# Graph network with a nearest-neighbour search on one core: weights doubled ahead of the gathers, differences in halves, and a block's find moved ahead of a fold

## The chip, the cores and the metric

The kernel runs on one core of one Trainium2 chip. The metric is the device time of one execution in microseconds, lower is better; the time before is the median of three runs. Engines: PE is TensorE (PEld its weight loads), DVE is VectorE, ACT is ScalarE, POOL is GpSimd, SP is SyncE, which here only starts DMA transfers.

## What is computed

`x` is 8192 by 128, `adj` is a dense symmetric 8192 by 8192 matrix in f32. Cut to what matters:

```python
def lap(A, v):
    d = 1 / sqrt(A.sum(-1))
    return d[:, None] * (A @ (d[:, None] * v))
z = leaky_relu(lap(adj, x) @ W1 + b1, 0.1)
d2 = maximum(sq(z)[:, None] + sq(z)[None, :] - 2 * z @ z.T, 0)
S = exp(-sqrt(d2 + 1e-10) / 2)
S = where(rank of S in its row < 4, S, 0)      # the four nearest nodes of each node
out = layernorm(x + lap(S + adj, x) @ W2 + b2)
```

## The kernel before, in words

There are three stages, with nothing shared between them but their data. The first streams all of `adj` and makes z, the second (the **search**) finds for each of the 8192 nodes its four nearest, the third streams `adj` again with the new degrees and adds the neighbours. Every engine has its own instruction stream, written out by hand, which it runs strictly in order; the only coupling is by semaphores.

The search takes the nodes in 64 blocks b of 128. z lies transposed in SBUF, split in two f32r parts `z_hi` and `z_lo`. For a block:

- **POOL, `double(b, q)`, L1367 to 1370**: two small additions write 2·z of the block's 128 nodes to `zst`, the stationary operand of the block's products. There are two buffers, q = b mod 2, so `double(b + 2)` waits until PE is through with block b (`scores_done`).
- **PE, L653 to 674**: eight chunks cc of 1024 columns, each into a pair of PSUM banks, cc mod 4. A chunk has six f32r matmuls of 512 columns; an odd chunk has two more in bf16 (L672) that take off the norms. An even chunk is added onto norms that ACT has put into the banks before (`seed`). So a block has 56 matmuls: 6 for an even chunk, 8 for an odd one.
- **ACT, `rank(b, q)`, L847**: `begin_fours(b, q, 0)` copies chunk 0 from PSUM into the row `rows[q][:, 0]`; `seed(b, 4)` refills that pair; `square_diff` of an older block's second half; `seed(b, 6)`, which waits for the fold of chunk 2, whose banks it refills; `begin_fours(b, q, 1)` copies chunk 4; `seed(b + 1, 0)`; `square_diff(b - 2, q, 0)`; `seed(b + 1, 2)`.
- **DVE, `fold`, L1110 to 1120**: the maximum of a chunk in PSUM and the row: chunks 1, 2, 3 into the row that chunk 0 began, and 5, 6, 7 into the row that chunk 4 began. So each of 2048 places stands for four nodes. `best` (L1122, MAX8 over the 2048 places) needs all six folds, `find` (L1127, FIND_INDEX8) gives their places, `keep_pairs` (L1132) copies them to `gidx` for the gathers.
- **POOL, `gather_pairs`, L1372 to 1379**: four indirect DMAs, each fetching for 128 nodes one place's four candidates from z in HBM: 16 candidates per node into `zg[q]`. Then **`difference`**, L1381 to 1386: the node's own z is subtracted from all 16.
- **ACT, `square_diff`, L824**: 16 squares with a sum each, in two halves of eight. **DVE** then picks the four nearest of the 16 in four small steps, `negate`, `order`, `place`, `keep_nearest` (together `decide`).

What belongs to different blocks is interleaved. DVE's step `search(b)` (L1167) runs `best(b - 1)`, folds 1 and 2 of b, `negate(b - 3)`, `find(b - 1)`, `keep_pairs(b - 1)`, fold 3, `order(b - 3)`, fold 5, `place(b - 3)`, fold 6, `keep_nearest(b - 3)`, fold 7. POOL's loop (L1392) runs `gather_pairs(b)`, then `double(b + 2)`, then `difference(b)`. SP loads the block's own z (`load_zi`, L441) when `diff_done` shows that the buffer is free.

Behind block 63 a tail leads to the third stage: `find(63)`, `decide(61)`, `keep_pairs(63)`, the gathers and difference of block 63, its squares, `decide(63)`, then the weights S and the degrees, the scaling of x and a projection on PE (L694), on which the third stage's products wait. On ACT the tail begins with four conversions of `adj` tiles (`first_of_second`, L883), then the second half of block 61's squares (L888), then the squares of blocks 62 and 63. DVE converts three quarters (L1209, `second_of_second`) between `decide(62)` and `decide(63)`.

Of the kernel before, what the change touches and what calls it, by code (L numbers as in the profile page):

```python
# [29 lines left out]
P = 128  # L30
N = 8192
D = 128
NB = N // P
SB = 1024
NS = N // SB
# [5 lines left out]
TOPK = 4  # L41
# [69 lines left out]
def gnn_kernel(nc, at, an, xt, x, w12, b1, b2, out, q_dram, d_dram, z_dram):  # L111
    with ExitStack() as ctx:
# [154 lines left out]
        folded = sem("folded")  # L267
        pair_ready = sem("pair_ready")
        zi_sem = [sem(f"zi_sem{q}") for q in range(2)]
        zg_sem = [sem(f"zg_sem{q}") for q in range(2)]  # L270
        diff_done = sem("diff_done")
        diff_squared = sem("diff_squared")
        f_step = sem("f_step")
# [108 lines left out]
        def _(sp):  # L382
# [57 lines left out]

            def load_zi(b):  # L441
                if b > 1:
                    sp.wait_ge(diff_done, b - 1)
                sp.dma_start(zi[:, b % 2, :], nodes_of(b // BS)[:, b % BS, :]).then_inc(zi_sem[b % 2], 16)

            for b in range(2):
# [259 lines left out]
        def _(act):  # L706
# [115 lines left out]
                               ).then_inc(begun, 1)  # L822

            def square_diff(b, q, half):  # L824
                act.wait_ge(diff_done, b + 1)

                for c in range(2 * TOPK * half, 2 * TOPK * (half + 1)):
                    ins = act.activation(zg[q][:, c, :], zg[q][:, c, :], ACT.Square, accum_out=cand[q][:, c:c + 1])
                if half:
                    ins.then_inc(diff_squared, 1)  # L830
# [13 lines left out]
                act.activation(ps[:, pair:pair + 2, :].rearrange("p c i -> p (c i)"), norms[cc // 2], ACT.Copy  # L844
                               ).then_inc(seeded, 1)

            def rank(b, q, older=True, old=True, following=True):  # L847
                begin_fours(b, q, 0)
                seed(b, 4)
                if older:  # L850
                    square_diff(b - 3, 1 - q, 1)
                seed(b, 6)
                begin_fours(b, q, 1)
                if following:
                    seed(b + 1, 0)
                if old:
                    square_diff(b - 2, q, 0)
                if following:
                    seed(b + 1, 2)

# [4 lines left out]
            seed(0, 0)  # L865
            seed(0, 2)
            for b in range(2):
                rank(b, b, False, False)
            rank(2, 0, False)
            rank(3, 1)  # L870
            with act.Fori(2, NB // 2 - 1) as h:
                for q in range(2):
                    rank(h * 2 + q, q)
            rank(NB - 2, 0)
# [10 lines left out]

            for v in range(4):
                first_of_second(v)
            square_diff(NB - 3, 1, 1)  # L888
            for q in range(2):
                for half in range(2):  # L890
                    square_diff(NB - 2 + q, q, half)
# [64 lines left out]
        def _(dve):  # L956
# [210 lines left out]
            def search(b, q, later=True):  # L1167

                best(b - 1, 1 - q)
                fold(b, q, (1, 2))  # L1170
                if later:
                    negate(b - 3, 1 - q)
                find(b - 1, 1 - q)
                keep_pairs(b - 1, 1 - q)
                fold(b, q, (3,))
                if later:
                    order(b - 3)
                fold(b, q, (5,))
                if later:
                    place(b - 3)  # L1180
                fold(b, q, (6,))
                if later:
                    keep_nearest(b - 3)
                fold(b, q, (7,))
# [149 lines left out]
        @block.gpsimd  # L1334
        def _(pool):
            pool.memset(ident[:, :], 0.0).then_inc(const_step, 1)
            pool.memset(ones[:, :], 1.0).then_inc(const_step, 1)
            pool.memset(mhalf[:, :], -0.5).then_inc(const_step, 1)
            pool.memset(negsel[:, :], 0.0).then_inc(const_step, 1)


            pool.memset(mean[:, 0, :], -1.0 / P).then_inc(const_step, 1)
            pool.memset(mean[0:HP, 1, :], 0.0).then_inc(const_step, 1)
            pool.wait_ge(const_step, 6)
            pool.memset(mean[HP:P, 1, :], -1.0 / HP).then_inc(const_step, 1)
            pool.wait_ge(const_step, 7)
            pool.affine_select(out=ident[:, :], in_=ident[:, :], compare_op=ALU.not_equal, fill=1.0, base=0,
                               pattern=[[-1, P]], channel_multiplier=1).then_inc(neg_step, 1)
            for t, p0 in enumerate((0, 64, 96)):
                pool.wait_ge(neg_step, t + 1)  # L1350
                pool.memset(negsel[p0:p0 + 1, :], -1.0).then_inc(neg_step, 1)
            pool.wait_ge(neg_step, 4)

            for i in range(NS):
                cols = slice(i * BS, (i + 1) * BS)
                pool.wait_ge(rn_ready, i + 1)
                pool.tensor_tensor(dn[:, cols], rn[:, cols], mhalf[:, 0:BS], ALU.pow).then_inc(d_ready, 1)  # L1357

            for f in range(Z_POOL):
                cols = slice(f * SB, (f + 1) * SB)  # L1360
                pool.wait_ge(z_hi_ready, f + 1)
                pool.wait_ge(zt_done, f + 1)
                pool.wait_ge(zsq_ready, f + 1)
                pool.tensor_tensor(z_lo[:, cols], U[:, cols], z_hi[:, cols].bitcast(F32), ALU.subtract
                                   ).then_inc(z_lo_ready, 1)

            def double(b, q):  # L1367
                for t, v in enumerate((z_hi, z_lo)):
                    zb = v[:, bass.ds(b * P, P)].bitcast(F32)
                    pool.tensor_tensor(zst[:, q, t, :], zb, zb, ALU.add).then_inc(z_staged, 1)  # L1370

            def gather_pairs(b, q, ks):  # L1372
                for k in ks:
                    if k == 0:
                        pool.wait_ge(pair_ready, b * 2 + 2)
                        plain(pool)
                    pool.indirect_dma_start(zg[q][:, 4 * k:4 * k + 4, :].rearrange("p c d -> p (c d)"), None, z_dram,  # L1377
                                            bass.IndirectOffsetOnAxis(ap=gidx[:, q, k:k + 1], axis=0)
                                            ).then_inc(zg_sem[q], 16)

            def difference(b, q, n):  # L1381

                pool.wait_ge(zg_sem[q], n * (16 * TOPK))
                pool.wait_ge(zi_sem[q], n * 16)
                pool.tensor_tensor(zg[q], zg[q], zi[:, q:q + 1, :].to_broadcast([P, 4 * TOPK, D]), ALU.subtract
                                   ).then_inc(diff_done, 1)

            pool.wait_ge(z_lo_ready, 1)
            for q in range(2):
                double(q, q)  # L1390
            pool.wait_ge(z_lo_ready, NS)
            with pool.Fori(0, NB // 2 - 1) as g:  # L1392
                for q in range(2):
                    gather_pairs(g * 2 + q, q, range(TOPK))
                    pool.wait_ge(scores_done, g * (2 * NS) + NS * (q + 1))
                    double(g * 2 + (q + 2), q)
                    difference(g * 2 + q, q, g + 1)
            for q in range(2):
                gather_pairs(NB - 2 + q, q, range(TOPK))
                difference(NB - 2 + q, q, NB // 2)  # L1400


            def gather(blk):

                if blk > 3:
                    pool.wait_ge(gsum_ready, blk - 3)
                for k in range(TOPK):
                    pool.indirect_dma_start(G[blk % 4][:, k, :], None, q_dram,  # L1408
                                            bass.IndirectOffsetOnAxis(ap=topi[:, blk, k:k + 1], axis=0)
                                            ).then_inc(g_sem[blk % 4], 16)  # L1410

            def add_bias(i):
                pool.wait_ge(x_loaded, (i + 1) * 16)
                pool.tensor_tensor(xin, xin, b2b[:, :, :].to_broadcast([P, BS, D]), ALU.add).then_inc(base_step, 1)

            def add_neighbours(i):
                pool.wait_ge(gsum_ready, (i + 1) * BS)
                pool.wait_ge(base_step, 2 * i + 1)
                pool.tensor_tensor(xin, xin, gsum[:, i % 2, :, :], ALU.add).then_inc(base_step, 1)

            def root(i):
                pool.wait_ge(ln_step, i * LN_OPS + (LN_OPS - 1))
                pool.tensor_tensor(stat[:, 3, :], stat[:, 3, :], mhalf[:, 0:BS], ALU.pow).then_inc(rstd_ready, 1)

            pool.wait_ge(nodes_ready, 1)
            for j in range(NS):
                pool.wait_ge(q_stored[j], 16)
            for blk in range(NB):
                i, b = divmod(blk, BS)
                gather(blk)  # L1430
                if i and b == 2:
                    add_neighbours(i - 1)
                if b == 7:
                    add_bias(i)
                    if i:
                        root(i - 1)
            add_neighbours(NS - 1)
            root(NS - 1)
# [34 lines left out]
```

## Time and profile before

| | |
|---|---|
| runs, us | 2972.62 median (2970.69 to 2989.86, three runs) |
| the profiled execution's own time, us | 2968.17 |
| its span, us | 2966.3 |
| first stage, us from the start | 0 to about 1077 |
| search, PE's first to last product | 1077.9 to 2161.0 |
| tail to the third stage's first product | to 2217.9 |
| third stage | to 2966.3 |
| busy, share of the span | PE 87%, DVE 77%, ACT 59%, POOL 43% |
| mean granted TensorE clock | 0.927 |

A time in a row of the timeline is the start, from the start of the span, then the duration; the brackets say how long the engine had stood idle and what released it. A wait for several semaphores is put down to the one that came last.

### The profile page before, as it was taken

The page shows a single profiled execution, that of the slowest core. Times are in us where ns is not written, and L with a number is a line of the kernel's source. Part 1 is how long each engine was busy: PE and PEld are TensorE (multiplying, and loading weights), DVE is VectorE, ACT ScalarE, POOL GpSimd, SP SyncE. Part 2 cuts the span into 40 slices and gives each one's busy share as a digit, 9 for nine tenths or more (in the row PEclk, how much of TensorE's full clock was granted, in tenths as well). Part 3 has the DMA queues.
Part 4 walks back from the last instruction along what each step waited for, and adds up shares of the span by engine and source line. Part 5 has one row for each costly group of instructions (what it writes and reads, how often), then busy time and mean ns, then how long its engine had stood idle before and what let it go on. Part 6 is the DMA issues. An engine that isn't in the chain of part 4 may idle for free.

```text
span 2966.3 us, 31868 instructions
## 1 busy us (share of the span) xinstructions
PE 2572.6 (87%) x9616; PEld 1778.4 (60%) x9684; DVE 2297.9 (77%) x2026; ACT 1745.9 (59%) x3652; POOL 1265.8 (43%) x757
## 2 busy tenths in 40 slices
PE   2579899999998978888888888888849999999997
PEld 2234344456676656566565566565538877778876
DVE  6556646568998967777777777777769999999998
ACT  1333242144555756666666666666657887888886
POOL 0000000000000125555555555555538988888985
PEclk7789999999999989989998999898979999999999
DMA  9999999999998842222222222222249999999996
GB/s 404 421 422 422 421 421 421 406 384 403 400 380 335 318 179 61 68 66 61 74 61 60 74 61 65 69 61 62 73 151 384 392 401 396 400 401 405 408 401 257
DMA packets 165678, 789.95 MB, mean 266 GB/s; under 512 B 20369, under 2 KB 61522, under 8 KB 83026
## 3 DMA queue, kind: packets, MB, share of 16 engines
q1 hardware_dynamic: 128594, 700.66, 58.9%
q0 software_dynamic: 28672, 83.92, 9.6%
q10 hardware_dynamic: 8320, 4.19, 0.5%
q8 instruction: 51, 0.84, 0.1%
q14 instruction: 41, 0.34, 0.0%
HBM read 776.08 MB, written 12.62 MB: 266 GB/s over the span
## 4 chain that ended last, share of the span: by engine, by line
PE 42%; DMA 18%; DVE 14%; issue 12%; POOL 8%; ACT 5%; POOLq 0%; DVEq 0%; SPq 0%; ACTq 0%
PE ps L576 12%; PE ps L667 12%; DMA quarter<-at 9%; PE ps L530 9%; DMA quarter<-an 8%; PE ps L552 7%; DVE idx L1130 5%; DVE quarter_part L1209 4%; POOL zg L1377 3%; POOL ystage L1377 3%; POOL zst L1370 2%; ACT quarter_part L883 1%; PE ps L672 1%; DVE ring L1119 1%; DVE part L975 1%
## 5 line engine op out<-in xcount | busy, mean ns | idle before, releaser
L667 PE MATMUL ps<-z_hi,zst 128*128 128x512 f32 x2048 | 830.5, 474 | 150.6 <-POOL zst L1370 146.9
L1119 DVE TENSOR_TENSOR ring<-ps,ring 128x1024 f32<-128x1024 f32 x384 | 469.0, 1221 | 265.2 <-PE ps L672 253.9
L576 PE MATMUL ps<-quarter_part,q_hi 128*128 128x512 f32 x2048 | 635.7, 392 | 23.0 <-DVE quarter_part L1209 17.2
L1209 DVE TENSOR_TENSOR quarter_part<-quarter,quarter_part 128x2048 fp32r<-128x2048 f32 x256 | 597.1, 2373 | 30.3 <-ACT quarter_part L883 19.9
L530 PE MATMUL ps<-quarter,Y 128*128 128x512 f32 x1216 | 548.4, 613 | 44.5 <-DMA quarter<-at 41.0
L667 PEld LDWEIGHTS ps<-z_hi,zst 128*128 128x128 f32 x2048 | 431.6, 211 | 246.3 <-issue 165.0
L883 ACT ACTIVATE quarter_part<-quarter 128x2048 fp32r<-128x2048 f32 x256 | 490.3, 1919 | 143.3 <-DMA quarter<-at 115.2
L576 PEld LDWEIGHTS ps<-quarter_part,q_hi 128*128 128x128 f32 x2048 | 383.3, 188 | 110.5 <-issue 25.5
L530 PEld LDWEIGHTS ps<-quarter,Y 128*128 128x128 f32 x1216 | 237.9, 197 | 347.7 <-issue 343.7
L667 PE MATMUL ps<-z_lo,zst 128*128 128x512 f32 x1024 | 433.7, 424 | 0.0
L715 ACT ACTIVATE quarter<-quarter 128x1024 f32<-128x1024 f32 x168 | 176.0, 1048 | 405.4 <-DMA quarter<-an 405.2
L1357 POOL TENSOR_TENSOR dn<-rn,mhalf 128x8 f32<-128x8 f32 x8 | 20.9, 2616 | 890.8 <-DVE rn L997 793.6
L576 PE MATMUL ps<-quarter_part,q_lo 128*128 128x512 f32 x1024 | 399.9, 391 | 0.0
L821 ACT ACTIVATE ring<-ps 128x1024 f32<-128x1024 f32 x128 | 131.2, 1025 | 323.0 <-PE ps L667 323.0
L552 PE MATMUL ps<-quarter_part,y_parts 128*128 128x512 f32 x1248 | 300.4, 401 | 14.3 <-DVE quarter_part L1048 14.2
L1408 POOL DMA_INDIRECT diag<-q_dram,part x128 | 290.9, 2272 | 45.8 <-issue 36.6
L736 ACT ACTIVATE quarter_part<-quarter 128x2048 fp32r<-128x2048 f32 x104 | 199.0, 1916 | 176.4 <-DMA quarter<-at 130.0
L1408 POOL DMA_INDIRECT ystage<-q_dram,part x128 | 270.8, 2115 | 70.0 <-issue 36.5
L552 PEld LDWEIGHTS ps<-quarter_part,y_parts 128*128 128x128 f32 x1248 | 239.9, 193 | 70.3 <-issue 19.7
L1048 DVE TENSOR_TENSOR quarter_part<-quarter,quarter_part 128x2048 fp32r<-128x2048 f32 x104 | 234.0, 2286 | 32.2 <-ACT quarter_part L736 21.1
L667 PEld LDWEIGHTS ps<-z_lo,zst 128*128 128x128 f32 x1024 | 214.8, 210 | 40.8
L576 PEld LDWEIGHTS ps<-quarter_part,q_lo 128*128 128x128 f32 x1024 | 193.1, 189 | 40.9
(138 smaller groups left out, 3150.6 us busy)
## 6 DMA issues: line engine op xcount, KB each, us to landing
quarter<-at SPq DMA_DIRECT2D x528, 1024.0 KB, 9.0
quarter<-an SPq DMA_DIRECT2D x112, 1024.0 KB, 22.8
U<-xt SPq DMA_DIRECT2D x2, 2048.0 KB, 9.6
z_dram<-part ACTq DMA_DIRECT2D x8, 512.0 KB, 3.6
ztmp<-z_dram SPq DMA_DIRECT2D x64, 64.0 KB, 1.8
q_dram<-Y SPq DMA_DIRECT2D x8, 512.0 KB, 5.3
U<-x SPq DMA_DIRECT2D x8, 512.0 KB, 10.4
out<-ystage SPq DMA_DIRECT2D x8, 512.0 KB, 9.7
```

What stands on the lines that cost most here:

```text
L530: mm = pe.matmul(ps[:, pair + c, :], Y[:, col * BS + 2 * k + b, :], quarter[:, PLACES[4 * n + k], b, c * CH:(c + 1) * CH], start=(k + b == ...
L552: mm = pe.matmul(ps[:, pair + c, :], w, quarter_part[:, a, b, c * CH:(c + 1) * CH], start=(k + b + t == 0), stop=(k == 3 and b == 1 and t ...
L576: mm = pe.matmul(ps[:, pair + c, :], w[:, j * BS + 2 * k + b, :], quarter_part[:, a, b, c * CH:(c + 1) * CH], start=(j + k + b == 0 and a ...
L667: mm = pe.matmul(ps[:, pair + c, :], zst[:, q % 2, w, :], v[:, cols], start=(t == 0 and cc % 2 == 1), stop=(t == 2 and cc % 2 == 0), skip_ ...
L715: act.activation(quarter[:, place, b, :], quarter[:, place, b, :], ACT.Copy, accum_out=nat[:, row % 2, 2 * k + b, col - row - 1:col - row] ...
L736: act.activation(quarter_part[:, HI1[(u - 1) % len(HI1)], :, :], quarter[:, PLACES[4 * n + k], :, :], ACT.Copy).then_inc(hi_ready, 1)
L883: act.activation(quarter_part[:, HI2[v % len(HI2)], :, :], quarter[:, RAW2[v % len(RAW2)], :, :], ACT.Copy).then_inc(hi2_ready, 1)
L1048: dve.tensor_tensor(quarter_part[:, LO1[(u - 1) % len(LO1)], :, :], quarter[:, PLACES[4 * n + k], :, :], quarter_part[:, HI1[(u - 1) % len ...
L1119: dve.tensor_tensor(rows[q][:, g, :], ps[:, 2 * t:2 * t + 2, :].rearrange("p c i -> p (c i)"), rows[q][:, g, :], ALU.max).then_inc(folded, 1)
L1209: dve.tensor_tensor(quarter_part[:, LO2[v % len(LO2)], :, :], quarter[:, RAW2[v % len(RAW2)], :, :], quarter_part[:, HI2[v % len(HI2)], :, ...
L1377: pool.indirect_dma_start(zg[q][:, 4 * k:4 * k + 4, :].rearrange("p c d -> p (c d)"), None, z_dram, bass.IndirectOffsetOnAxis(ap=gidx[:, q ...
L1408: pool.indirect_dma_start(G[blk % 4][:, k, :], None, q_dram, bass.IndirectOffsetOnAxis(ap=topi[:, blk, k:k + 1], axis=0)).then_inc(g_sem[b ...
```

## The change

Four edits, all in the search:

1. POOL runs a new function `candidates(b, q, n)`: it waits for the squares of block b - 2 (`diff_squared`) and for PE's last chunk of block b, runs `double(b + 2)`, and only then `gather_pairs(b)` and `difference(b)`.
2. `difference` is two instructions of eight candidates each. Each half has its own gather semaphore, two gathers to a half, and its own count of `diff_done`. `load_zi` counts in halves.
3. ACT's `rank(b)` squares both halves of block b - 2: the first half behind `seed(b, 4)`, the second behind `seed(b + 1, 0)`. Before, the first of these places held the second half of block b - 3. The squares at L888 in the tail go away.
4. DVE's `search(b)` runs fold 1 alone ahead of `negate`, `find` and `keep_pairs`; fold 2 comes behind them, together with fold 3.

```diff
             def load_zi(b):
                 if b > 1:
-                    sp.wait_ge(diff_done, b - 1)
+                    sp.wait_ge(diff_done, 2 * (b - 1))
...
             def square_diff(b, q, half):
-                act.wait_ge(diff_done, b + 1)
-
+                act.wait_ge(diff_done, b * 2 + (half + 1))
...
-            def rank(b, q, older=True, old=True, following=True):
+            def rank(b, q, old=True, following=True):
                 begin_fours(b, q, 0)
                 seed(b, 4)
-                if older:
-                    square_diff(b - 3, 1 - q, 1)
+                if old:
+                    square_diff(b - 2, q, 0)
                 seed(b, 6)
                 begin_fours(b, q, 1)
                 if following:
                     seed(b + 1, 0)
                 if old:
-                    square_diff(b - 2, q, 0)
+                    square_diff(b - 2, q, 1)
                 if following:
                     seed(b + 1, 2)
...
-            square_diff(NB - 3, 1, 1)
             for q in range(2):
                 for half in range(2):
                     square_diff(NB - 2 + q, q, half)
...
             def search(b, q, later=True):
                 best(b - 1, 1 - q)
-                fold(b, q, (1, 2))
+                fold(b, q, (1,))
                 if later:
                     negate(b - 3, 1 - q)
                 find(b - 1, 1 - q)
                 keep_pairs(b - 1, 1 - q)
-                fold(b, q, (3,))
+                fold(b, q, (2, 3))
...
-                                            ).then_inc(zg_sem[q], 16)
+                                            ).then_inc(zg_sem[q][k // 2], 16)
...
             def difference(b, q, n):
-                pool.wait_ge(zg_sem[q], n * (16 * TOPK))
                 pool.wait_ge(zi_sem[q], n * 16)
-                pool.tensor_tensor(zg[q], zg[q], zi[:, q:q + 1, :].to_broadcast([P, 4 * TOPK, D]), ALU.subtract
-                                   ).then_inc(diff_done, 1)
+                for half in range(2):
+                    c = slice(2 * TOPK * half, 2 * TOPK * (half + 1))
+                    pool.wait_ge(zg_sem[q][half], n * (8 * TOPK))
+                    pool.tensor_tensor(zg[q][:, c, :], zg[q][:, c, :],
+                                       zi[:, q:q + 1, :].to_broadcast([P, 2 * TOPK, D]), ALU.subtract
+                                       ).then_inc(diff_done, 1)
...
-            with pool.Fori(0, NB // 2 - 1) as g:
+            def candidates(b, q, n, old=True):
+
+                if old:
+                    pool.wait_ge(diff_squared, b - 1)
+                pool.wait_ge(scores_done, b * NS + NS)
+                double(b + 2, q)
+                gather_pairs(b, q, range(TOPK))
+                difference(b, q, n)
+
+            for q in range(2):
+                candidates(q, q, 1, False)
+            with pool.Fori(1, NB // 2 - 1) as g:
                 for q in range(2):
-                    gather_pairs(g * 2 + q, q, range(TOPK))
-                    pool.wait_ge(scores_done, g * (2 * NS) + NS * (q + 1))
-                    double(g * 2 + (q + 2), q)
-                    difference(g * 2 + q, q, g + 1)
+                    candidates(g * 2 + q, q, g + 1)
             for q in range(2):
+                pool.wait_ge(diff_squared, NB - 3 + q)
                 gather_pairs(NB - 2 + q, q, range(TOPK))
                 difference(NB - 2 + q, q, NB // 2)
```

## Rows read from the trace of the kernel before

**Rows 1.** Windows: engines' busy time (x instructions), granted clock, DMA share, GB/s; search.
```profile
1109.00:2145.00 1036.00, 894.01 (x3355) 619.47 (x3416) 759.27 (x1031) 662.81 (x2302) 557.31 (x425) 0.90 0.23 65
```

**Rows 2.** Waits, 1109 to 2145: us in total, times, longest.
```profile
PE ps L667 <- POOL zst L1370: 144.6, 61, 4.2
```

**Rows 3.** Chain that ended last, one block, in order of time.
```profile
1514.85 3.88 PE ps L667 x9
...
1522.60 2.30 DVE idx L1130
...
1526.18 0.97 POOL zg L1377
...
1531.80 3.91 PE ps L667 x9
```

**Rows 4.** Timeline of DVE, from fold 2 of block 62 to fold 7 of block 63.
```profile
2135.86 1.23 DVE L1119 TENSOR_TENSOR ring<-ps,ring 128x1024 f32<-128x1024 f32 x1 [0.16 <-PE ps L667]
...
2139.81 0.17 DVE L1137 COPY gidx<-idx 128x4 uint32<-128x4 uint32 x1
2139.96 1.23 DVE L1119 TENSOR_TENSOR ring<-ps,ring 128x1024 f32<-128x1024 f32 x1
...
2141.18 1.21 DVE L1119 TENSOR_TENSOR ring<-ps,ring 128x1024 f32<-128x1024 f32 x1
...
2142.51 1.22 DVE L1119 TENSOR_TENSOR ring<-ps,ring 128x1024 f32<-128x1024 f32 x1
...
2144.14 1.22 DVE L1119 TENSOR_TENSOR ring<-ps,ring 128x1024 f32<-128x1024 f32 x1 [0.26 <-PE ps L672]
2145.51 2.30 DVE L1125 MAX8 top<-ring 128x8 f32<-128x2048 f32 x1
...
2152.80 1.23 DVE L1119 TENSOR_TENSOR ring<-ps,ring 128x1024 f32<-128x1024 f32 x1 [0.16 <-PE ps L667]
...
2161.08 1.22 DVE L1119 TENSOR_TENSOR ring<-ps,ring 128x1024 f32<-128x1024 f32 x1 [0.29 <-PE ps L672]
```

**Rows 5.** Timeline of DVE, fold 7 of block 0 to fold 7 of block 1.
```profile
1092.71 1.23 DVE L1119 TENSOR_TENSOR ring<-ps,ring 128x1024 f32<-128x1024 f32 x1 [0.61 <-PE ps L672]
1094.08 2.30 DVE L1125 MAX8 top<-ring 128x8 f32<-128x2048 f32 x1
1096.29 2.46 DVE L1119 TENSOR_TENSOR ring<-ps,ring 128x1024 f32<-128x1024 f32 x2
...
1105.59 1.23 DVE L1119 TENSOR_TENSOR ring<-ps,ring 128x1024 f32<-128x1024 f32 x1 [0.61 <-PE ps L672]
```

**Rows 6.** Timeline of ACT: `seed(63, 6)` behind fold 2.
```profile
2154.06 1.03 ACT L844 ACTIVATE ps<-norm 128x1024 f32<-128x1024 f32 x1 [0.26 <-DVE ring L1119]
```

**Rows 7.** Timeline of POOL: the fourth gather and the difference of block 61.
```profile
2144.53 0.94 POOL L1377 DMA_INDIRECT zg<-z_dram,gidx  x1 [0.30 <-issue]
...
2148.46 4.61 POOL L1385 TENSOR_TENSOR zg<-zg,ztmp 128x2048 f32<-128x2048 f32 x1 [2.20 <-DMA zg<-z_dram,gidx]
```

**Rows 8.** One line's instructions: ns min/median/max, first and last start; first stage.
```profile
L1364 POOL TENSOR_TENSOR z_lo<-U,z_hi x6: 2362/2399/2855, 980.4 to 1058.8; 128x1024 fp32r<-128x1024 f32 x6
```

**Rows 9.** Windows, columns as in rows 1: a block's start; a third-stage pause.
```profile
1514.80:1518.00 3.20, 3.15 (x8) 2.51 (x8) 1.45 (x1) 0.11 (x1) 1.26 (x1) 0.50 0.31 93
...
2519.00:2523.00 4.00, 2.94 (x13) 2.16 (x12) 4.00 (x3) 1.92 (x2) 3.70 (x2) 1.00 0.99 401
```

**Rows 10.** Timeline of PE: the first matmuls behind the third-stage pause.
```profile
2520.89 0.70 PE L576 MATMUL ps<-quarter_part,q_hi 128*128 128x512 f32 x2 [1.06 <-DVE quarter_part L1209]
```

**Rows 11.** Timeline of DVE in the tail: `negate(61)` and `negate(63)`.
```profile
2170.76 0.17 DVE L1142 TENSOR_SCALAR ncand<-cands 128x16 f32<-128x16 f32 x1 [3.51 <-ACT zg L828]
...
2193.93 0.17 DVE L1142 TENSOR_SCALAR ncand<-cands 128x16 f32<-128x16 f32 x1 [10.48 <-ACT zg L828]
```

**Rows 12.** Timeline of POOL in the tail: fourth gather and difference of block 63.
```profile
2177.01 2.86 POOL L1377 DMA_INDIRECT zg<-z_dram,gidx  x1 [0.30 <-issue]
2184.59 4.49 POOL L1385 TENSOR_TENSOR zg<-zg,ztmp 128x2048 f32<-128x2048 f32 x1 [4.73 <-DMA zg<-z_dram,gidx]
```

More of the change, by code:

```diff
@@ L269, in gnn_kernel @@
         zi_sem = [sem(f"zi_sem{q}") for q in range(2)]
-        zg_sem = [sem(f"zg_sem{q}") for q in range(2)]
+        zg_sem = [[sem(f"zg_sem{q}{half}") for half in range(2)] for q in range(2)]
         diff_done = sem("diff_done")
@@ L867, in _ @@
             for b in range(2):
[L868 to L871, printed above, removed]
+                rank(b, b, False)
+            with act.Fori(1, NB // 2 - 1) as h:
                 for q in range(2):
```

## The prediction

> **What bounds the kernel now.** I read the windows by stage first. The search holds 1036 of the 2966 us, and nothing in it is full: PE is busy for 894 us at a granted clock of 0.90, DVE for 759, ACT for 663, POOL for 557, and the DMA share is 0.23 [rows 1]. So a loop of waits sets the pace, not an engine. The view of waits names it: PE stands 144.6 us in 61 stalls for `zst`, 2.37 us each [rows 2]. The chain of waits shows how it closes: PE starts a block (1514.85), DVE folds chunks 1 and 2 and runs the find of the block before (1522.60), POOL issues four gathers (from 1526.18) and doubles the weights behind them, and PE starts again (1531.80) [rows 3]. The doubling of block b + 2 has no need of the gathers of block b; it is behind them only because POOL runs in order.
>
> The pace is the distance from fold 7 of block 1 (1105.59, [rows 5]) to fold 7 of block 63 (2161.08, [rows 4]): 1055.49 us over 62 blocks, **17.02 us a block**. What PE needs by itself stands in the same trace: blocks 0 and 1 had their weights in time, and their fold 7s are 1105.59 - 1092.71 = **12.88 us** apart [rows 5], which is 0.230 us for each of 56 matmuls. The difference of 4.14 us is the stall of 2.37 and the clock: for 3.2 us behind each stall it is granted at 0.50 (1.2 GHz), with 8 matmuls in a time that holds 13.9 at 0.230 [rows 9], which costs 5.9 x 0.230 = 1.36 us; the rest is the restart of the pipeline.
>
> **The doubling goes first.** In the new order `double(b + 2)` waits for the last chunk of block b and for the squares of block b - 2, which ACT has in its list ahead of `seed(b + 1, 2)`. Queued behind it on POOL are the gathers of b, but their `gidx` comes only 7.5 us behind fold 7 of b (below), so the two additions fit in that wait. PE needs the weights a whole block after they are allowed. The 2.37 us, the 1.36 us of slow clock and the restart go away. What is late next has to be found by walking the loops.
>
> **DVE's own loop.** Count from the start of fold 7 of block b - 1. `best` starts 1.37 later (2145.51 - 2144.14, [rows 4]); fold 1 follows 2.21 later (1096.29 - 1094.08, [rows 5]), at 3.58. In the new order `negate`, `find` and `keep_pairs` stand between fold 1 and fold 2. They stood between folds 2 and 3 before, where start to start is 2139.96 - 2135.86 = 4.10 us [rows 4], so fold 2 starts at 7.68 and `gidx` is written at 3.58 + 3.95 = 7.5 (2139.81 - 2135.86, [rows 4]). Then fold 3 is 1.22 behind, fold 5 another 1.22, fold 6 1.33, fold 7 1.63, the last with a 0.26 us wait in it that mostly covers DVE's own small steps [rows 4]. Sum: 7.68 + 1.22 + 1.22 + 1.33 + 1.63 = 13.08 us. If nothing held DVE, it and not PE would set the pace at 13.1, and the order of the pieces would not matter.
>
> **What edit 4 adds.** It moves fold 2 behind the find by 4.10 - 1.22 = 2.9 us, and ACT waits for that fold. `seed(b, 6)` starts 1.26 behind the start of fold 2 (2154.06 - 2152.80, [rows 4, 6]): at 8.94. Queued behind it on ACT is `begin_fours(b, 1)`, without which DVE can't start fold 5. It is the same size and takes 1.03 us [rows 6]: 8.94 + 1.03 + 1.03 = 11.00, and with a signal of about 0.04 fold 5 starts at 11.04, where DVE alone would have been at 7.68 + 2.44 = 10.12. Then fold 6 at 12.37 and fold 7 at **14.00 us**. The loop runs fold 7, `best`, fold 1, `find`, fold 2, `seed` 6, `begin_fours` 1, folds 5, 6, 7. PE is not in it. With back-to-back ACT starts and a fold 7 without its wait, it comes down to 13.8; I take 13.95.
>
> **PE beside it.** Chunk 6 needs `seed(b, 6)`, done at 9.97. PE is through with the block before at about 13.4 - 13.95 = -0.6, and 42 matmuls bring it to chunk 6 at about 9.1, so it pauses some 1.0 us a block there, and that is the whole of 13.95 - 12.88. Chunks 6 and 7 are 14 matmuls, 3.2 us: chunk 7 is ready at 9.97 + 0.1 + 3.2 = 13.3 to 13.5, half a microsecond before DVE asks. Does the clock survive the pause? In the third stage a pause of 1.06 us is followed by two matmuls in 0.70 us, and the granted clock stays at 1.00, 2.4 GHz [rows 9, 10]. So I count nothing.
>
> The Trainium skill's page "TensorE: Matmul & The Clock Gate", in its section on psum-queue depth-cycling, describes kernels in which short idle times between groups of matmuls at each turn through the PSUM banks make the clock fall and return over and over. By that rule the new pause would be paid with a slow stretch in every block (second rival); by the row it costs nothing.
>
> **Differences in halves, squares moved.** POOL's fourth gather starts 4.72 us behind `gidx` (2144.53 - 2139.81, [rows 4, 7]), at about 12.2, and the first half can start at its end, 13.2. The price of a half stands between half of 4.61 and the whole of it [rows 7]; a subtraction of 128x1024, the size of a half, took 2.40 [rows 8], so I take 2.3 to 2.4. The fourth gather has landed 3.93 us behind its start (2148.46 - 2144.53, [rows 7]): second half from 16.1 to 18.5. This count starts at fold 7 of block b. ACT reaches the first half behind `seed(b + 2, 4)`, at about 3.5 us of the next count (chunk 0 copied by 2.5, the seed another 1.03), which is 13.95 + 3.5 = 17.4 here, against 15.6 when it is ready: 1.8 us of slack. Another 3 us could pass before `seed` 6 is late, because ACT idles there for fold 2 (8 squares take 2.4, half of the 4.85 below). So the halves bring nothing in the loop, and the squares stay hidden under ACT's waits. POOL has about 11 us of work in a block of 14. SP's `load_zi` waits for the same moment as before.
>
> **The tail** is a chain, and there the halves count. `negate(61)` waited 3.51 us for squares that stood behind four conversions on ACT [rows 11]; now they are done in block 63, and `keep_pairs(63)` and its gathers come 3.3 us sooner. The fourth gather took 7.58 us from start to difference, amid loads of `adj` that DVE's conversions release [rows 12], against 3.93 in the loop [rows 7]; started earlier it is ahead of them: up to 3.6. From there to `negate(63)` it was 2193.93 - 2184.59 = 9.34 us, of difference 4.49 and squares 4.85 [rows 11, 12]; with the first half of each done, half of it is left: 4.6. Sum 11.5, lower bound 7.9 if the gather stays slow; I take 11. DVE's three conversions end about 1 us before `negate(63)` would be ready, so they are just covered.
>
> **Sum.** 62 x (17.02 - 13.95) = 190.3, and 11 in the tail: 201.3 us. The profiled execution took 2968.17 us, and 2968.2 - 201.3 = 2766.9. It lies 4.4 below the median of the three runs, so on their scale **2771 us**. The first and third stages are untouched.
>
> **The rivals.**
> - *DVE's own pace.* The hold of fold 5 by ACT is smaller than I make it, and the loop runs at 13.08: 62 x 3.94 + 11 = 255, 2717 us. For it: DVE is within 0.9 of the bound. Against: ACT's order `seed` 6, `begin_fours` 1 is fixed, and both durations are in rows. Chance 0.10.
> - *The clock falls at the new pause.* Then chunks 6 and 7 take 3.2 + 1.36, chunk 7 is ready at 9.97 + 0.1 + 4.6 + 0.15 = 14.8, and the loop runs through PE: 62 x 2.2 + 11 = 147, 2825 us. For it: the clock fell at each pause of 2.37 [rows 2, 9]. Against: the row at 1.06 [rows 10]. 0.15.
> - *A half costs as much as a whole.* POOL would need 4.7 for the gathers, 9.2, 0.8 for the doubling and 0.3 of issue, 15.0 a block: 62 x 2.0 + 8 = 132, 2841 us. Against: [rows 8]. 0.04.
> - *The doubling is still late*, say because the squares it now waits for hold it. Only the earlier find counts, one fold and its wait, 1.38 us: 62 x 1.38 + 8 = 94, 2879 us. Against: these squares have a block of slack. 0.04.
> - *Slower.* PE, paused once in each block at a new place, gets the low clock for much longer. The block costs 12.88 + 0.197 for each slow matmul, so it passes 17.02 from 21 slow ones of 56, that is 9 us; at 1.2 GHz throughout, 23.9 us a block and 3400 us in all. Against: in the present trace the clock is back after 3.2 us, at a longer pause. 0.03.
>
> **How the numbers follow.** Forecast 0.62, rivals 0.10, 0.15, 0.04, 0.04, 0.03, and 0.02 for what I have not seen. The forecast's own range is 2755 to 2790 (13.8 to 14.2 a block, tail 8 to 12). To hold 0.8 the range takes in the fallen clock: 2745 to 2835. It leaves out DVE's own pace, the late doubling and the slower case. 1% is about what a measurement of this kernel can tell from no change: faster by more than that in every case but the last two, so faster 0.95, within 1% 0.02, slower 0.03.
>
> **What would show it.** No wait of PE for `zst`; in its place about 1 us a block for ACT's `seed` at chunk 6; DVE waiting about 0.9 us for ACT at fold 5 and nowhere else; fold 7 to fold 7 13.95; a granted clock near 1.00 over the search. DVE without a wait would mean the first rival; a stretch at 0.50 in each block the second; POOL without a wait for `gidx` the third. The forecast fails if any of ACT's first-half squares wait for POOL, since `seed` 6 stands right behind them.

## The result and the profile after

| | before | after |
|---|---|---|
| median, us | 2976.92 (4 runs) | 2898.52 (4 runs, 2890.94 to 2901.56) |
| profiled execution, us | 2968.17 | 2890.94 |
| ratio | | 0.9727, 95% interval 0.9687 to 0.9767 |

The change is faster by 2.7%. 2771 us was forecast, with 2745 to 2835 as the range; the time lies 64 us above it, so the prediction was wrong: the direction right, the gain 78 us where 201 were forecast.

First the windows of the search, with the columns of [rows 1].

```profile
1109.00:2145.00 1036.00, 875.21 (x3528) 614.54 (x3589) 917.96 (x1105) 687.81 (x2434) 593.91 (x504) 0.94 0.27 76
```

In the same stretch of time DVE's busy time rose from 759 to 918 us. The stretch now takes in the tail and a part of the third stage, which accounts for some of it, but a look at DVE by line shows something else. The waits of the search come next: us in total, times, longest.

```profile
PE ps L667 <- ACT ps L843: 122.3, 58, 3.0
...
DVE ring L1115 <- ACT ring L821: 40.9, 59, 0.7
```

PE's wait for `zst` [rows 2] is gone. In its place is the forecast pair: PE waits for ACT's `seed` of chunk 6, but 2.1 us each and not 1.0; DVE waits 0.7 us each for `begin_fours` 1, where 0.9 was forecast. The pace is read from the `best` of blocks 1 and 63 (timeline of DVE).

```profile
1105.69 2.29 DVE L1121 MAX8 top<-ring 128x8 f32<-128x2048 f32 x1
...
2092.44 2.29 DVE L1121 MAX8 top<-ring 128x8 f32<-128x2048 f32 x1
```

That is 986.75 / 62 = **15.92 us a block**, against 17.02 before and 13.95 forecast. The blocks are not alike. From one `best` to the next, the first are 13.81, 14.20 and 13.97 us for blocks 2 to 4, as forecast, then nearly all are 15.9 to 16.2, and two more stand at 13.9 and one at 15.1. Here are two neighbouring blocks, from the last steps of the one to the last steps of the other (timelines of DVE, then of POOL).

```profile
1145.86 0.16 DVE L1153 COPY part<-stat 128x4 f32 x1
1145.93 0.16 DVE L1154 COPY part<-stat 128x4 uint32 x1
1146.30 1.22 DVE L1115 TENSOR_TENSOR ring<-ps,ring 128x1024 f32<-128x1024 f32 x1 [0.21 <-DVE part L1154]
...
1158.63 1.22 DVE L1115 TENSOR_TENSOR ring<-ps,ring 128x1024 f32<-128x1024 f32 x1
1159.77 2.23 DVE L1153 COPY part<-stat 128x4 f32 x1
1161.92 0.16 DVE L1154 COPY part<-stat 128x4 uint32 x1
1162.29 1.22 DVE L1115 TENSOR_TENSOR ring<-ps,ring 128x1024 f32<-128x1024 f32 x1 [0.21 <-DVE part L1154]
```

```profile
1145.95 4.80 POOL L1383 TENSOR_TENSOR zg<-zg,ztmp 128x1024 f32<-128x1024 f32 x2 [0.40 <-DMA zg<-z_dram,gidx]
...
1158.50 0.95 POOL L1373 DMA_INDIRECT ystage<-z_dram,gidx  x1 [0.30 <-issue]
1159.57 2.41 POOL L1383 TENSOR_TENSOR ystage<-ystage,ztmp 128x1024 f32<-128x1024 f32 x1
1162.23 2.41 POOL L1383 TENSOR_TENSOR ystage<-ystage,ztmp 128x1024 f32<-128x1024 f32 x1 [0.25 <-DMA ystage<-z_dram,gidx]
```

`keep_nearest` copies four f32 values per partition. At 1145.86 the copy starts 0.09 us ahead of POOL's subtraction and takes 0.16. One block later it starts 0.20 behind it and takes 2.23, until POOL's first half ends at 1161.98. The fold right after it, and those beside POOL's second half, take their 1.22. So the copy seems to be shut out while POOL subtracts. The whole line in both kernels (ns min/median/max; before it was L1157):

```profile
L1153 DVE COPY part<-stat x64: 158/2188/2414, 1132.0 to 2116.9; 128x4 f32 x60, 128x4 f32<-128x4 f32 x4
```

```profile
L1157 DVE COPY part<-stat x64: 157/158/232, 1139.8 to 2195.0; 128x4 f32 x60, 128x4 f32<-128x4 f32 x4
```

54 of the 64 copies are long and hold 114 us between them, 2.1 each, and in two more blocks the second copy, L1154, is the long one (2.38 and 2.39 us). The blocks of 15.9 to 16.2 us are longer than the forecast 13.95 by just that.

### The profile page after: what moved, and what is told of

Read it like the earlier page. It is cut to its first block, busy times and chain, and to the rows that moved or that the text cites. A ratio compares the mean times of both kernels' runs of the same rounds, so it can differ in the third digit from the quotient of the medians.

```text
span 2889.1 us, 32028 instructions
## 1 busy us (share of the span) xinstructions
PE 2523.2 (87%) x9616; PEld 1749.0 (61%) x9684; DVE 2407.8 (83%) x2026; ACT 1731.1 (60%) x3652; POOL 1277.3 (44%) x821
## 4 chain that ended last, share of the span: by engine, by line
PE 38%; DVE 22%; DMA 16%; issue 16%; ACT 6%; POOL 1%; DVEq 1%; SPq 0%; ACTq 0%; POOLq 0%
PE ps L576 11%; PE ps L530 11%; DMA quarter<-at 9%; PE ps L552 7%; DMA quarter<-an 7%; PE ps L667 6%; DVE ring L1115 5%; DVE idx L1126 5%; DVE quarter_part L1205 4%; DVE part L1153 3%; ACT ring L821 2%; ACT ps L843 1%; ACT quarter_part L880 1%; DVE U L1285 1%; DVE quarter_part L1044 1%
## 5 line engine op out<-in xcount | busy, mean ns | idle before, releaser
L667 PE MATMUL ps<-z_hi,zst 128*128 128x512 f32 x2048 | 790.4, 453 | 131.8 <-ACT ps L843 131.8
L667 PEld LDWEIGHTS ps<-z_hi,zst 128*128 128x128 f32 x2048 | 409.5, 200 | 222.4 <-ACT ps L843 150.7
L667 PE MATMUL ps<-z_lo,zst 128*128 128x512 f32 x1024 | 414.9, 405 | 0.0
L843 ACT ACTIVATE ps<-norm 128x1024 f32<-128x1024 f32 x128 | 131.7, 1029 | 290.2 <-DVE ring L1115 288.1
L1416 POOL DMA_INDIRECT diag<-q_dram,part x128 | 282.2, 2205 | 50.6 <-issue 35.4
L667 PEld LDWEIGHTS ps<-z_lo,zst 128*128 128x128 f32 x1024 | 203.1, 198 | 36.0
```

The source lines that it names most:

```text
L667: mm = pe.matmul(ps[:, pair + c, :], zst[:, q % 2, w, :], v[:, cols], start=(t == 0 and cc % 2 == 1), stop=(t == 2 and cc % 2 == 0), skip_ ...
L1416: pool.indirect_dma_start(G[blk % 4][:, k, :], None, q_dram, bass.IndirectOffsetOnAxis(ap=topi[:, blk, k:k + 1], axis=0)).then_inc(g_sem[b ...
```

## The experiments

The theory: a copy from SBUF to SBUF on DVE can't run while POOL subtracts, and the changed order put the two at the same time. The rivals: the copy itself got slow, or ACT's order and PE's pause set the pace and the long copy only shows slack. The periods below are those from the `best` of block 1 to that of block 63, over 62.

**Copy at another time.** `order`, `place` and `keep_nearest` each come one fold earlier.

```diff
-                fold(b, q, (2, 3))
+                fold(b, q, (2,))
                 if later:
                     order(b - 3)
-                fold(b, q, (5,))
+                fold(b, q, (3,))
                 if later:
                     place(b - 3)
-                fold(b, q, (6,))
+                fold(b, q, (5,))
                 if later:
                     keep_nearest(b - 3)
-                fold(b, q, (7,))
+                fold(b, q, (6, 7))
```

> The changed kernel with order, place and keep_nearest each one fold earlier (behind folds 2, 3 and 5). Theory (the f32 copy of keep_nearest can't start while POOL subtracts, and stands there for the 2.2 us of a half): the copy comes at about 12.3 us of a block's count, a microsecond ahead of POOL's first half at 13.3, and negate at 4.7 is just behind the second half's end at 4.4. The stall goes, the period falls from 16.05 to 13.95, the time from 2898 to about 2770. Rival 1 (the copy itself got slow, through its register address or its wait): it takes 2.2 us wherever it stands, the time stays near 2898. Rival 2 (ACT's order, or PE's pause of 2.8 us and the clock, sets the 16.05 and the long copy is only slack being shown): 2880 to 2900.

Measured: 2791.66 us, ratio to before 0.9361 (0.9333 to 0.9389), period 14.08. The same copy:

```profile
L1153 DVE COPY part<-stat x64: 158/159/325, 1131.8 to 2004.6; 128x4 f32 x60, 128x4 f32<-128x4 f32 x4
```

A shift of one fold is worth 107 us. The first rival falls: the instruction, its register address and its wait are the same, and it takes 0.16 us.

**Another kind of instruction at the same time.** The two copies become reductions over an axis of one element.

```diff
-                dve.tensor_copy(topv[:, bass.ds(b, 1), :], stat[:, 2:3, 0:TOPK]).then_inc(f_step, 1)
-                dve.tensor_copy(topi[:, bass.ds(b, 1), :], stat[:, 3:4, 0:TOPK].bitcast(U32)).then_inc(f_step, 1)
+                for dst, src in ((topv, stat[:, 2, 0:TOPK]), (topi, stat[:, 3, 0:TOPK].bitcast(U32))):
+                    dve.tensor_reduce(dst[:, bass.ds(b, 1), :].rearrange("p b k -> p (b k)"),
+                                      src.rearrange("p (k a) -> p k a", a=1), AX.X, ALU.max).then_inc(f_step, 1)
```

> The changed kernel with the two copies of keep_nearest at their old place, but as reductions over an axis of one element. Theory (only some kinds of DVE instruction are shut out while POOL subtracts: the folds, MAX8 and FIND_INDEX8 aren't): if a reduction isn't either, it takes 0.2 us beside POOL, period about 14.0, time about 2770. If any small SBUF-to-SBUF instruction is shut out, 2.2 us again and 2898. Rival 2 (ACT's order sets 16.05): 2898.

Measured: 2783.82 us, ratio 0.9339 (0.9302 to 0.9376), period 13.97. DVE and POOL at one such place (timelines of each):

```profile
1509.07 0.21 DVE L1154 TENSOR_REDUCE part<-stat 128x4 f32 x2
```

```profile
1508.92 4.93 POOL L1384 TENSOR_TENSOR zg<-zg,ztmp 128x1024 f32<-128x1024 f32 x2 [0.17 <-DMA zg<-z_dram,gidx]
```

Both reductions start 0.15 us into POOL's subtraction and are through 0.21 us later. Same bytes, same place, same waits: it is the kind of instruction that is shut out, not DVE's small accesses at large. The second rival falls too, since nothing was changed on ACT or PE.

**No subtraction.** POOL's `tensor_tensor` in `difference` is replaced by a bare `sem_inc(diff_done, 1)`; the kernel leaves out the distances, everything else runs.

```diff
-                    pool.tensor_tensor(zg[q][:, c, :], zg[q][:, c, :],
-                                       zi[:, q:q + 1, :].to_broadcast([P, 2 * TOPK, D]), ALU.subtract
-                                       ).then_inc(diff_done, 1)
+                    pool.sem_inc(diff_done, 1)
```

> The changed kernel without POOL's subtractions: the squares are taken of the raw gathered rows, so distances are not computed; everything else runs. Theory: nothing shuts the copy out, 0.16 us each, period 13.95, time about 2765. Rival 1 and rival 2: 2.2 us and 16.05 as before, 2895.

Measured: 2777.83 us (one run), period 13.90, the copies at 157/160/384 ns. Nearly every block has 13.91 us. This is the prediction's walk along the loop, without what it left out: 13.95 was its number. It is 6 us below the run with the reductions, inside that run's own spread (2771.73 to 2790.24); beside DVE instructions that aren't shut out the subtractions cost next to nothing.

**Whole differences.** Edit 2 undone inside the changed kernel.

```diff
                 for half in range(2):
-                    c = slice(2 * TOPK * half, 2 * TOPK * (half + 1))
                     pool.wait_ge(zg_sem[q][half], n * (8 * TOPK))
-                    pool.tensor_tensor(zg[q][:, c, :], zg[q][:, c, :],
-                                       zi[:, q:q + 1, :].to_broadcast([P, 2 * TOPK, D]), ALU.subtract
-                                       ).then_inc(diff_done, 1)
+                pool.tensor_tensor(zg[q], zg[q], zi[:, q:q + 1, :].to_broadcast([P, 4 * TOPK, D]), ALU.subtract
+                                   ).then_inc(diff_done, 2)
```

> The changed kernel with the difference as one instruction of 16 candidates, as before the change. Theory: POOL now starts when the fourth gather has landed, at 16.2 of the count, and runs for 4.6 us to 20.8. The copy at 13.5 is free of it, but negate at 4.7 of the next count is inside, until 20.8 less the period P: P = 13.95 + (20.8 - P) - 4.7, so P = 15.0; the long instruction is then negate, about 1.2 us, not the copy. Time about 2840. Rival 1: the copy stays at 2.2 us. If halves matter only for the tail: 2903.

Measured: 2894.52 us (one run), period 15.93. The lines of `negate` and of the copy:

```profile
L1138 DVE TENSOR_SCALAR ncand<-cands x64: 164/1946/3997, 1127.9 to 2118.7; 128x16 f32<-128x16 f32 x64
```

```profile
L1153 DVE COPY part<-stat x64: 157/160/220, 1136.3 to 2119.8; 128x4 f32 x60, 128x4 f32<-128x4 f32 x4
```

The stall moved to the instruction that was named beforehand, so a `tensor_scalar` from SBUF to SBUF is shut out as well. Its size was missed: 15.0 was expected as a steady state, but the blocks come out uneven, many short ones of 14.6 and long ones of 17. A late `negate` delays the next gathers and so may free the block after; that reading was not tested. A part of the miss is PE: over 1109 to 1960 DVE waits for chunk 7 (L672) 22 times, 22.7 us in all, where the changed kernel has 2.3 us of it. ACT's squares also wait for POOL now, 158 us in 54 waits, where the changed kernel has one such wait of 0.2, but no `seed` 6 is late for it: it starts 1.26 us behind the start of fold 2 in every block from the third on, as in both kernels. So the halves keep `negate` and the squares free, but bring nothing in this kernel's sum: 2894.52 is the changed kernel's own time.

These rows also show where a held instruction is let in. `negate` starts inside the subtraction and ends with it, although the doubling follows on POOL without a gap:

```profile
1506.16 2.14 DVE L1138 TENSOR_SCALAR ncand<-cands 128x16 f32<-128x16 f32 x1
```

```profile
1503.65 4.63 POOL L1382 TENSOR_TENSOR zg<-zg,ztmp 128x2048 f32<-128x2048 f32 x1 [2.96 <-DMA zg<-z_dram,gidx]
1508.22 0.41 POOL L1366 TENSOR_TENSOR zst<-z_hi 128x128 fp32r x1
```

**Edit 4 undone.** Folds 1 and 2 ahead of `negate` and `find`, fold 3 behind.

```diff
-                fold(b, q, (1,))
+                fold(b, q, (1, 2))
...
-                fold(b, q, (2, 3))
+                fold(b, q, (3,))
```

> The changed kernel with edit 4 undone: folds 1 and 2 ahead of negate, find and keep_pairs, fold 3 behind them. The prediction said that edit 4 costs 0.9 us a block through seed 6 and begin_fours on ACT; undone, DVE alone sets 13.1. By the theory of the shut-out copy the find moves 1.2 us later, and with it POOL: its first half starts at 14.5 of the count, behind the copy at 12.6, its second half ends at 19.6 - P, and negate at 5.95 waits for that: P = 13.1 + 13.65 - P, so 13.4. Time about 2745, below both kernels. If the find's place doesn't matter: 2898 (with the copy shut out) as the changed kernel.

Measured: 2747.76 us, ratio 0.9232 (0.92 to 0.9264), period 13.54. The copy is free and `negate` waits a little, as expected:

```profile
L1153 DVE COPY part<-stat x64: 157/158/170, 1131.2 to 1972.0; 128x4 f32 x60, 128x4 f32<-128x4 f32 x4
L1138 DVE TENSOR_SCALAR ncand<-cands x64: 175/556/2367, 1124.4 to 1971.0; 128x16 f32<-128x16 f32 x64
```

Edit 4 costs 2898.5 - 2747.8 = 151 us here. It costs twice: `seed` 6 is late, and the find, a fold earlier, pulls the gathers and with them the first half of the subtraction onto the copy.

**Nothing shut out.** As the run before it, with `negate` behind `keep_pairs` and the reductions in place of the copies.

```diff
-                if later:
-                    negate(b - 3, 1 - q)
                 find(b - 1, 1 - q)
                 keep_pairs(b - 1, 1 - q)
+                if later:
+                    negate(b - 3, 1 - q)
```

> As the one before, with negate behind keep_pairs and the two copies of keep_nearest as reductions, so that no DVE instruction that is shut out falls into POOL's subtractions. Theory: DVE's own 13.0 to 13.1 us a block, PE pauses near zero, granted clock near 1.00; time about 2727. If something besides the fold order and the copies holds DVE, 13.9 and 2780.

Measured: **2717.77 us**, ratio to before 0.914 (0.9106 to 0.9174), the best version; it beats both kernels. The `best` of blocks 1 and 63:

```profile
1106.15 2.30 DVE L1121 MAX8 top<-ring 128x8 f32<-128x2048 f32 x1
...
1916.50 2.30 DVE L1121 MAX8 top<-ring 128x8 f32<-128x2048 f32 x1
```

810.35 / 62 = 13.07 us, DVE's own 13.08 of the prediction, and near PE's 12.88 [rows 5]. Against the run with the reductions alone, 13.97, the places of fold 2 and `negate`, changed together, are worth 0.90 us a block; 0.9 was the forecast price of edit 4.

**Edit 1 alone, on the kernel before.**

```diff
-                    gather_pairs(g * 2 + q, q, range(TOPK))
                     pool.wait_ge(scores_done, g * (2 * NS) + NS * (q + 1))
                     double(g * 2 + (q + 2), q)
+                    gather_pairs(g * 2 + q, q, range(TOPK))
```

> The kernel before with edit 1 alone: the doubling ahead of the gathers, whole differences, old order on DVE and ACT. The loop through the gathers is gone; DVE alone would give 13.1. But the whole subtraction runs from 17.4 to 22.0 of the count, and negate at 5.95 of the next stands in it: 14.6 in the mean by the simple sum, up to 16 if it comes out uneven as in the run with whole differences. Time 2825 to 2915. Rival (the halves or the find's place are what brings the gain): near 2975.

Measured: 2897.08 us (one run), period 15.80, `negate` at 174/2726/3958 ns. Moving the gathers behind the doubling gives the changed kernel's whole gain: its median is 1.4 us away, so the other three edits sum to nothing. The wait moves with them: here it is `negate` that POOL holds, in the changed kernel the copy.

**Edit 1 undone in the changed kernel.**

```diff
-                double(b + 2, q)
                 gather_pairs(b, q, range(TOPK))
+                double(b + 2, q)
```

> The changed kernel with edit 1 undone: gathers, then the doubling, then the halves. The loop PE, fold 1, find, gathers, doubling, PE is closed again, shorter than before by one fold and its wait, 1.38 us: 15.6 us a block, PE waiting 2.4 us for the doubling in each, and the copy not shut out since the subtraction starts behind the doubling; time about 2883, within 1% of the changed kernel. If the new loop is the copy's only, 2898 with the copy at 2.2 us.

Measured: 3069.69 us (one run), 95 us above the kernel before (2975.13 beside it): a miss, and the most telling one. DVE and POOL around one copy:

```profile
1524.23 5.16 DVE L1153 COPY part<-stat 128x4 f32 x1
```

```profile
1523.90 0.41 POOL L1366 TENSOR_TENSOR zst<-z_hi 128x128 fp32r x1
1524.26 0.40 POOL L1366 TENSOR_TENSOR zst<-z_lo 128x128 fp32r x1
1524.61 4.75 POOL L1383 TENSOR_TENSOR zg<-zg,ztmp 128x1024 f32<-128x1024 f32 x2
```

POOL has four instructions back to back, with the gathers' data for both halves there in time. The copy, which met the first, ends only when the last does, 5.16 us later; it was not let in between them. Of the 58 copies that met such a row of instructions, 54 waited to its end, 28 of them through all four, and four got in behind the first addition. Nearly every block has 18.93 us, though PE waited only 9.5 us in all for `zst`. Whether the expected loop of 15.6 us exists, the run doesn't show: in two blocks at the start the copy was through within 0.4 us, and they took 14.2.

What lets a held instruction in stays open. In the changed kernel all 54 copies get in behind the first half. In the block shown above POOL has a gap of 0.25 us there, waiting for a gather, but in twelve others the halves stand less than 0.1 us apart, and at 1286.08 they touch. And in the three runs with whole differences, with edit 4 undone and with edit 1 alone, `negate` met the difference 176 times with the doubling right behind it, and got in between them each time. So a wait through several of POOL's instructions is what this one run shows, and not the rule.

## Why the prediction was wrong, point by point

**The loop through the gathers** was the bound and edit 1 opens it: right. No wait for `zst` is left, and edit 1 alone is 78 us under the kernel before.

**DVE's own loop, 13.08**: right as the time of DVE by itself; 13.07 was measured where no copy and no `tensor_scalar` on DVE was held for long.

**What edit 4 adds, 14.0 less a little**: right. The first blocks show 13.8 to 14.2 and the run without subtractions 13.90.

**The step that failed** is the sum that makes the pace of this: "Then fold 3 is 1.22 behind, fold 5 another 1.22, fold 6 1.33, fold 7 1.63". The 1.63 from fold 6 to fold 7 was taken from [rows 4], where POOL was issuing gathers, and carried over to a moment at which the same text puts POOL's first half. In the trace before, the copy lies 1.15 behind fold 6 (2143.66 - 2142.51, [rows 4]):

```profile
2143.66 0.16 DVE L1157 COPY part<-stat 128x4 f32 x1
```

So it was due at 12.37 + 1.15 = 13.5, and the prediction has POOL's first half from 13.2. It works out that half for ACT's sake and never asks what DVE runs beside POOL. The text ahead of it calls the semaphores the only coupling between the engines; this is a second one. The term was 1.63 and measured 3.7 in the median of the held blocks, 109 us more over blocks 2 to 63. The profiled execution lies 124 us above the forecast 2766.9 of its scale: this term is 109 of them, the tail (below) 3.8, and the rest is spread over the other steps of a block. Without it the time would have been inside the range, as the runs with the copy moved (2791.66) and with the reductions (2783.82) are.

The Trainium skill had the rule, on its page "SBUF — State Buffer", section "SBUF: two separate sides": VectorE and GpSimd share a pair of SBUF ports as an exclusive lock, and a VectorE instruction in a 2-port performance mode, or with two inputs in SBUF beside a GpSimd instruction that reads SBUF, blocks fully while GpSimd has it, for the whole instruction; whichever started first gets it. The runs agree: copy and `tensor_scalar` from SBUF wait, the folds (one input in PSUM), MAX8, FIND_INDEX8 and the reductions don't, and a copy that starts 0.09 us ahead of POOL isn't held. The length agrees in every run but the last, in which a copy waits through four instructions.

**The halves bring nothing in the loop**: right in the sum, 2894.52 without them, but wrong as a mechanism. They put the start of the subtraction 2.9 us earlier (13.2 against 16.1 of the prediction's count), onto the copy, and keep it off `negate`.

**PE's pause and the clock.** The pause is 2.1 us, not 1.0, since the copy delays everything behind it, and the granted clock over 1109 to 2145 is 0.94: 23 times in the search it falls to 0.50 (1.2 GHz), as at 1523.90 for 3.4 us. In the run with the copy moved the pause is 0.9 us and the clock rounds to 1.00 (2.4 GHz). The windows of the one and of the other:

```profile
1523.90:1527.30 3.40, 3.40 (x8) 2.72 (x9) 2.13 (x6) 3.37 (x13) 2.57 (x4) 0.50 0.72 186
```

```profile
1200.00:1960.00 760.00, 711.27 (x2969) 496.82 (x3021) 683.36 (x914) 572.83 (x2051) 502.33 (x432) 1.00 0.28 79
```

So "I count nothing" held at the pause for which it was said, and the rule of the Trainium skill's page "TensorE: Matmul & The Clock Gate" on short idle times, which was weighed against it, would have been the wrong choice at 0.9 us; at 2.1 us the clock does fall and return. In the changed kernel this costs little: over 1109 to 1960 DVE waits 2.3 us in all for chunk 7.

**The tail**: 11 us forecast, 7.2 measured. From fold 7 of block 63 to the third stage's first product it was 2217.91 - 2161.08 = 56.8 and is 2140.75 - 2091.07 = 49.7. The gathers of block 63 came 3.6 us sooner (3.3 forecast), difference and squares took 3.7 off (4.6), but the fourth gather stayed slow (0.7 off, not 3.6), and from `negate(63)` to the product it took 0.9 longer. DVE's three conversions, which have two inputs in SBUF, met POOL's subtractions too:

```profile
2102.33 8.84 DVE L1205 TENSOR_TENSOR quarter_part<-quarter,quarter_part 128x2048 fp32r<-128x2048 f32 x3 [0.50 <-PE ps L694]
```

It was 6.70 for the three before. Here POOL was held as well:

```profile
2105.46 3.56 POOL L1383 TENSOR_TENSOR zg<-zg,ztmp 128x1024 f32<-128x1024 f32 x1
2110.26 3.11 POOL L1383 TENSOR_TENSOR zg<-zg,ztmp 128x1024 f32<-128x1024 f32 x1 [1.24 <-DMA zg<-z_dram,gidx]
```

A half takes 2.41 in the loop. Each of these started while one of DVE's conversions was running, and the third conversion in turn started inside the first half, so whoever is second waits. Together: 1055.49 - 986.75 = 68.7 in the loop, 7.2 in the tail and 1.3 in the first stage are the 77.2 between the two profiled executions.

**The rivals.** None of the five was it. The fallen clock was given 0.15 at 2825; the clock did fall, but not in each block, and it did not set the pace. The late doubling, at 2879, came nearest by its number and by nothing else. The case "slower" was looked for on PE; a slower kernel did exist one undone edit away, by a wait on DVE.

## What to carry to other kernels

When a change moves work on GpSimd in time, write down what VectorE runs in that stretch, and by kind: here a copy of 4 or a `tensor_scalar` of 16 values per partition waited at least to the end of the GpSimd instruction that it met (2.41 and 4.6 us), and in one kernel through the next ones too; a fold from PSUM or a reduction didn't. A duration read from the trace holds only with the neighbours it had there. And an edit that feeds one chain earlier (the find) is to be priced on what it pushes later (`seed` 6) and on what it pulls along (the subtraction).

## What was not expected of the hardware

- A copy of 128x4 f32 on VectorE can wait through a row of back-to-back GpSimd instructions, 5.16 us through four; but some 170 times in other runs a held `tensor_scalar` got in behind the one that it met, where the next followed without a gap. What decides it is open.
- 0.09 us decides: a copy that starts that far ahead of GpSimd's subtraction takes 0.16 us, one that starts 0.02 behind it, at 1269.93, takes 2.39.
- GpSimd waits as well: two subtractions of 2.41 us took 3.56 and 3.11 beside VectorE's conversions with two inputs in SBUF.
- A reduction over an axis of one element moves the same four values in 0.15 us (147 ns median) and is not shut out.
